# Message stage of a graph network: TensorE begins an epoch when the scatters of two epochs before have landed

**Trace summary.** The page is one execution under the profiler, slowest core; times in us unless marked ns, Lnnn a source line. Parts: engine busy times, 40 slices in busy tenths (PEclk is TensorE's granted clock), DMA queues, the critical chain, the costliest instruction groups (busy, mean ns, idle before and its releaser), DMA issues. The chain is left out here.

```text
span 4852.0 us, 109402 instructions
## 1 busy us (share of the span) xinstructions
PE 3749.9 (77%) x31805; PEld 2956.0 (61%) x31805; DVE 3709.0 (76%) x7179; ACT 1408.5 (29%) x3804; POOL 3134.7 (65%) x3214
## 2 busy tenths in 40 slices
PE   4788888888888888877999956766777777666676
PEld 3565666565665566666999845555555555555554
DVE  8988888888878887665888557777777777777775
ACT  4444444444444444330000412211111222221121
POOL 1577777777777777773000167777777777777775
PEclk9888888888888888888999978888888888888887
DMA  7555455555555555546999433333333333333332
GB/s 172 128 129 131 123 133 129 129 126 131 132 127 126 131 130 130 130 113 222 302 303 302 127 72 77 77 76 76 76 76 76 76 76 76 76 76 76 76 77 53
DMA packets 605069, 591.90 MB, mean 122 GB/s; under 512 B 183845, under 2 KB 486662, under 8 KB 604662
## 3 DMA queue, kind: packets, MB, share of 16 engines
q1 hardware_dynamic: 420070, 256.17, 22.8%
q0 software_dynamic: 151488, 262.69, 20.3%
q10 hardware_dynamic: 33424, 72.03, 4.6%
HBM read 431.87 MB, written 158.72 MB: 122 GB/s over the span
## 5 line engine op out<-in xcount | busy, mean ns | idle before, releaser
L1141 POOL DMA_INDIRECT messages<-stage,place x1568 | 1549.4, 988 | 594.1 <-issue 489.1
L2995 POOL DMA_INDIRECT q_fg<-f,q_index x1568 | 1523.7, 972 | 491.6 <-issue 459.0
L1445 PEld LDWEIGHTS ps_m<-by_attr,turned 128*128 128x128 f32 x6272 | 1047.2, 217 | 170.0 <-issue 155.0
L1445 PE MATMUL ps_m<-by_attr,turned 128*128 128x160 f32 x6272 | 1109.7, 338 | 14.6 <-ACT stage L1366 14.6
L3249 PE MATMUL q_ps_m<-q_prod,q_onehot_sh 128*32 128x160 f32 x12544 | 649.2, 360 | 366.6 <-DVE q_sums L3057 366.2
L1223 DVE SCALAR_TENSOR_TENSOR turned<-rel_row,quarter,flipped 128x512 f32<-128x512 uint8 x784 | 528.5, 746 | 353.8 <-PE ps_m L1445 351.4
L698 PE MATMUL ps_y<-w_xy,xt 32*128 32x256 f32 (+3 forms) x1152 | 483.8, 733 | 326.1 <-ACT xz L1335 326.1
L3249 PEld LDWEIGHTS q_ps_m<-q_prod,q_onehot_sh 128*32 128x32 f32 x12544 | 429.7, 129 | 496.5 <-DVE q_sums L3057 356.4
L3057 DVE SCALAR_TENSOR_TENSOR q_sums<-q_ps_m,split_q,q_sums 128x161 f32 x784 | 301.2, 384 | 339.9 <-issue 254.0
L1231 DVE STREAM_TRANSPOSE by_attr<-by_node 128x2048 f32<-128x2048 f32 (+1 forms) x294 | 551.1, 1926 | 0.0
L2035 PE MATMUL ps_g<-rows_in,local 128*128 128x161 f32 x3328 | 458.4, 300 | 35.2 <-DVE local L1991 35.2
(11 more groups left out here) (282 smaller groups left out, 4172.7 us busy)
## 6 DMA issues: line engine op xcount, KB each, us to landing
nat<-in_edge_attr SPq DMA_DIRECT2D x392, 256.0 KB
rows_in<-messages ACTq DMA_DIRECT2D x208, 324.0 KB, 3.4
rows_in<-messages SPq DMA_DIRECT2D x208, 324.0 KB, 3.4
rel_row<-rel_rows SPq DMA_DIRECT2D x98, 256.0 KB, 3.7
messages<-stage,place POOLq DMA_INDIRECT x1568
q_fg<-f,q_index POOLq DMA_INDIRECT x1568
q_a<-in_edge_attr SPq DMA_DIRECT2D x196, 64.0 KB, 2.0
messages<-zeros SPq DMA_DIRECT2D x31, 324.0 KB, 8.4
```

What stands on the lines that cost most here:

```text
L1141: nc.gpsimd.indirect_dma_start(out=msgs, out_offset=bass.IndirectOffsetOnAxis(ap=place[:, r, k:k + 1], axis=0), in_=stage[:, r, k, :], in_ ...
L1445: last = nc.tensor.matmul(ps_m[g % BANKS][:, k % 2 * D0:k % 2 * D0 + D0], turned[:, r, half, k * P:(k + 1) * P], by_attr[:, r, k, :, half] ...
L2995: nc.gpsimd.indirect_dma_start(out=fg[:, i, place_of(v), :], out_offset=None, in_=f_tab, in_offset=bass.IndirectOffsetOnAxis(ap=index[:, i ...
```

**Starting point.**

- time, median of 3 (lowest to highest): 4854.89 us (4850.04 to 4857.22)
- the profiled execution's own time, its span: 4853.73 us, 4852.0 us
- busy over the span: PE, DVE, ACT, POOL: 77%, 76%, 29%, 65%
- stretch 300 to 1800 us (message stage): PE, DVE, ACT, POOL busy: 1247.81, 1216.48, 680.30, 1122.01 us
- granted TensorE clock in that stretch, share of full speed: 0.82
- granted clock, 1003.40 to 1010.60 us and 1020.30 to 1025.00 us: 0.62 and 1.00

**Task.**

```python
xs, xv = _split(x, MUL0_N, MUL1_N)
es, ev = _split(e, MUL0_E, MUL1_E)
s1 = einsum('ea,eb,abc->ec', xs, es, W1) * ...
s2 = einsum('eai,ebi,abc->ec', xv, ev, W2) * ...
v1 = einsum('ea,ebi,abc->eci', xs, ev, W3) * ...
v2 = einsum('eai,eb,abc->eci', xv, es, W4) * ...
tp = concatenate([(s1 + s2) * inv_sqrt2, ((v1 + v2) * inv_sqrt2).reshape(E, -1)], -1)
...
messages = tp @ Wm + bm
agg = segment_sum(messages, row, N_NODES)        # row = src; x[col] with col = dst
upd = concatenate([node_features, agg], -1) @ Wu + bu
```

**Change tried.** TensorE gets one more wait, at the head of each epoch but the first two: the semaphore that counts the landed scatters of this half of `stage` must show that those of epoch n - 2 have landed. Nothing else is changed, and the same work is done in the same order on each engine.

```diff
-                        def epoch(t, r, ahead=True):
+                        def epoch(t, r, ahead=True, first=False):
                             n = t * 2 + r
+                            if not first:
+                                pe.wait_ge(s_out[r], t * (16 * EP))
                             for g in range(4):
                                 messages(t, r, g, ahead)
                             if ahead:
...
                         pe.sem_inc(s_mev, BANKS)
                         pe.sem_inc(s_msg, PAIRS0)
                         for r in range(2):
-                            epoch(0, r)
+                            epoch(0, r, first=True)
                         with pe.Fori(1, EPOCHS // 2 - 1) as t:
                             for r in range(2):
                                 epoch(t, r)
```

**Outcome.** Run time went up by 0.51%.

| | before | after |
|---|---|---|
| median of 8 runs each (lowest to highest) | 4853.69 us (4849.37 to 4857.22) | 4879.75 us (4869.97 to 4884.59) |
| profiled execution, its own time | 4853.73 us | 4873.51 us |
| its span | 4852.0 us | 4871.9 us |
| start of the last scatter of the stage | 2217.19 us | 2235.90 us |

The ratio is 1.0051, 95% interval 1.0040 to 1.0062: slower by 26 us. The profiled execution of the kernel after was among its faster ones, so its trace has to account for 19.9 us and not for 26. Of the 19.9 us between the two spans 18.7 us have arisen when the message stage issues its last scatter; what stands behind that point is the same program in both and takes 1.2 us longer.

What follows compares the result with a forecast made beforehand. GpSimd's 20.6 us of scatters an epoch was taken as the bound, level with a new loop of 20.7 us; 0.25 us more an epoch, 96 x 0.25 = 24 us, gave 4879 us, range 4835 to 4940 us.

Steps and rivals of the forecast that it cites:

- 0.25 us more an epoch: Message stage: the added time per epoch that the prediction took, 96 x 0.25 = 24 us in all.
- Two loops of equal length with jitter: Message stage: new loop of 20.7 us, level with GpSimd's 20.6 us; together they end later than either.
- GpSimd sets the pace: Message stage: 16 scatters, 0.988 us each and about 0.3 us between, need 20.6 us, against 21.1 us measured per epoch.
- Half epoch 8.1 us because TensorE is slow after a pause: TensorE's first half of an epoch, behind the landing: 5.5 us plus 2.6 us for slow matmuls after a pause.
- Landing 2 us, semaphores 0.3 us: Two terms of the new 20.7 us loop, beside the 8.1 us half epoch and eight scatters of 10.3 us.
- The attribute loads move towards the landings and may delay them: VectorE's masks follow TensorE's epoch, so these loads move some 5 us towards the scatters' landings and may delay them.
- The way to the other side: Message stage: later loads part from the scatters, GpSimd's 35 us of waits go, about 4815 us; faster had chance 0.17.

**Why the prediction held.**

**The outcome's main cause: a new loop, about as long as GpSimd's own work, closed through the gate of GpSimd's ninth scatter.** That scatter may be issued only when TensorE has done the first four groups (the half) of the next epoch, and TensorE now begins that epoch only when the scatters of the epoch ahead of the scatter's own have landed. The forecast was 4879 us, by 0.25 us more an epoch from this loop: landing, half, second eight scatters, landing. Measured were 4879.75 us against 4853.69 us, ratio 1.0051 (1.0040 to 1.0062). GpSimd's pauses before the ninth scatter of an epoch rose from one of 7.1 us to 38 with 35.6 us in all, and each ended 0.9 us after TensorE's fourth group. With the gate taken out of the changed kernel it took 4858.33 us, and out of the kernel before 4850.83 us: 7.5 us instead of 26 us, so some 70% of the loss needs the gate. With TensorE's wait moved ahead of its third group, so that two groups instead of four lie between the landing and the gate, the kernel took 4853.82 us, ratio 1.0004 (0.9995 to 1.0014). With the gate one group later, so that 3.4 us more work stands ahead of it, an epoch rose by 3.3 us, to 24.6 us, and the kernel to 5179.87 us (one run). A loop that sets the pace does this; a late epoch here and there would not.

**"0.25 us more an epoch": taken and not worked out, and right by some luck.** Two loops of equal length with jitter were named as the reason, but no term gave the size. In the traces the gate's pauses cost 28.5 us more, 0.30 us an epoch, longer scatter records 5.4 us, and 15.4 us came back at the first and second scatters: 0.19 us an epoch. That the forecast lies within 1 us of the median is more than this working could give.

**"GpSimd sets the pace": held.** It issued 1137 scatters in 1500 us before and 1128 after. Without the pauses, a scatter's start to the next was 1.29 us and 1.30 us on average. The Trainium skill, Perfetto Trace Analysis, section DMA Instruction — SWDGE (GPSIMD), says that the profiled end of such an instruction is the end of its descriptor work and not of the transfer. The trace agrees: the record takes 0.99 us, and the landing comes 1.4 us or more after its end.

**"Half epoch 8.1 us because TensorE is slow after a pause": right in kind, too large in size.** It took 5.51 us before and 7.2 us in the median after, 7.4 us on average, from 5.5 to 8.4 us. The pause ahead of it averages 5.0 us, and the granted clock is then at its lower level for part of the half. In one epoch it was 0.54 of full speed over the first 3.2 us and 1.00 behind them, and the 24 matmul records there took 3.64 us; in the next it was 0.50 over the first 3.4 us and 0.74 behind them, and the 24 took 4.79 us. The eight records ahead of them took 2.34 us in both, instead of 1.29 us before. What the clock alone costs in kernel time was not settled. The arithmetic says that a half of 5.5 us would leave 1.7 us more slack and end nearly all pauses, but both runs that kept TensorE busy moved something else too: with 24 needless matmuls ahead of the wait TensorE began 2.2 us after the landing (4861.22 us), with 12 the `rel_row` load was issued ahead of the last scatter's end in 40 of 82 epochs instead of 8 (4933.92 us).

**"Landing 2 us, semaphores 0.3 us": the loop's length came out near because two misses cancel.** Neither term was read from a row. The landing was 1.9 us on average after, 1.7 us in the median. Semaphores are 0.4 us from the landing to TensorE and 0.9 us from TensorE's group to the scatter, 1.3 us and not 0.3 us. So the loop is 0.4 + 7.4 + 0.9 + 10.2 + 1.9 = 20.8 us on average, against 20.7 us forecast and some 20.7 us of GpSimd's own work: level, as the prediction had it, by a half 0.7 us too long and semaphores 1.0 us too short. That is luck in the terms. In 47 of 81 epochs the loop was longer than 20.7 us. In epochs 14 to 95 those whose half held up a ninth scatter had a half of 7.6 us and a landing of 2.3 us on average, the others 7.2 us and 1.7 us.

**"The attribute loads move towards the landings and may delay them": wrong for this kernel.** The step took the attribute load for the one that matters and the shift for a loss, where it was a gain. VectorE's masks did come later, and with them a load of 256 KB that waits for them (`rel_row`). Before, it was issued within the 2.5 us ahead of the end of the last scatter in 57 of 82 epochs; after, in 8. The landing came earlier by 0.76 us on average, 2.68 to 1.92 us. This gave time back: GpSimd pauses 13 times in the stage before the second scatter of an epoch, idle for as long as the landing of the epoch before takes, plus 0.4 us, and these pauses fell from 39.7 us to 24.8 us. What the step feared did happen in the changed kernel without the gate: in 9 of 82 epochs an attribute load had been issued within the 4 us ahead of the end of the last scatter, the landing there took 5.0 us, and the 13 pauses were 39.3 us. The Trainium skill, DMA: Bandwidth & Descriptors, section Queues, rings and completion order, says that each DMA engine takes turns between its queues, a packet at a time. The delay of a scatter by a load on another queue fits that: 2.9 to 3.5 us with the load issued ahead of the scatter's end, 1.6 to 1.8 us with it issued behind.

**The way to the other side, "the loads part from the scatters and GpSimd's 35 us of real waits go": half of it happened.** The loads parted and 14.9 us came back, but twice as much, 28.5 us, was lost at the gate. The 4815 us named for it lie below the stated range of 4835 to 4940 us, and 35 us in 1500 us scaled to 2.05 ms are 48 us, which gives 4807 us.

**Open:** the 7.5 us that stay without the gate, ratio 1.0016 (1.0006 to 1.0025). In the traces the last scatter starts 8.7 us later than in the kernel before without the gate, of which 5.3 us are longer pauses before the second scatter and 3.9 us are scatter records longer by 2.5 ns. The pauses go with the attribute loads: the five longest of the 13, 22.6 us of the 39.3 us, are those with such a load issued within the 4 us ahead. But the kernel before and the same kernel without the gate differ by 5.7 us in this row as well (39.7 and 34.0 us), at equal times, so one trace each does not show where the 7.5 us go. Why the records are longer was not tested.

**What to carry to other kernels.**

A wait that an engine with 3.5 us of slack in 21 us takes over is not free if another engine's gate counts on that engine's progress: add up the whole loop (landing, semaphore, work behind it, semaphore, gated issues, landing) and compare it with the pace, and leave room for its longest rounds, not its median. Where a wait is wanted, put it as late in the order as it may stand; two groups later cost nothing measurable. And when a change moves an engine that is off the path, look at which load it releases and what is in flight then: here a load issued ahead of the end of the last scatter went with a landing of 3.5 us, and one issued behind it with 1.6 us.

**What the runs showed of the hardware.**

- GpSimd paused before scatter 112 k + 1 (counted from 0), 13 times in the stage, in every kernel traced, though no wait of the program for a landing stands between the first and second scatter of an epoch. The pause follows the landing of scatter 112 k - 1, the last of the epoch before, and not that of scatter 112 k, which had just been issued. From the end of its record the landing took 2.84, 3.37 and 1.81 us at three places of the kernel before, where GpSimd idled 3.26, 3.79 and 2.23 us, and 4.20 us in the kernel with 12 extra matmuls, where it idled 4.62 us: 0.34 to 0.43 us more in all 104 cases of the eight traces. Scatter 112 k itself could still be on its way: in the third of these places its semaphore was last raised 0.6 us after the next scatter had begun. The cause is not shown.
- Keeping TensorE busy with needless work held the granted clock at 1.00 from 300 to 1800 us where it left no pause, against 0.82, and the kernel was still 0.2% slower than the one before (ratio 1.0020, 1.0010 to 1.0029); the needless work had put TensorE's start 2.2 us behind the landing. With pauses of 0.29 us ahead of it the half epoch stayed at 5.5 us; with 5.07 us it took 8.0 us, at a granted clock of 1.00 and 0.66.
